# Turning the gate-up product of a routed expert on VectorE instead of TensorE

### Which function is being tuned?

```python
def _swiglu_ffn(x, wg, wu, wd):
    return jax.nn.silu(x @ wg) * (x @ wu) @ wd
...
top_w, top_i = jax.lax.top_k(probs, K)                       # K = 6 of E = 64 experts
...
for e in range(NS):                                          # NS = 2 shared experts, all rows
    shared = shared + _swiglu_ffn(x, sWg[e], sWu[e], sWd[e])
...
for e in range(E):                                           # D = F = 512
    routed = routed + _swiglu_ffn(x, Wg[e], Wu[e], Wd[e]) * gate[:, e:e + 1]
```

### What was edited?

VectorE transposes the product, in 32x32 blocks, straight from `hh` (or `hO`) in SBUF into `hT`; the TensorE transposes, and the copies out of PSUM behind them, go. `hT` becomes three buffers: two that alternate over the experts, and one for the overflow rows. A block transpose by VectorE puts other rows of the product on a partition than the transpose of TensorE did, and the down weights are loaded to match: partition p takes rows 4p to 4p+3 of the matrix, in one run of 8 KB, where it took two runs of 4 KB. The same is done in the path for experts with more than 128 rows.

```diff
-    m["hT"] = low[:, 1024:1536].rearrange("p (b n) -> p b n", b=2)
+    m["hT"] = [low[:, 1024:1280], low[:, 10528:10784], low[:, 1280:1536]]
...
             def load_down(slot, w):
-                sp.dma_start(dn[:, slot].rearrange("p (h c) n -> p h c n", h=2),
-                             w.rearrange("(h p c) n -> p h c n", h=2, c=2)).then_inc(s_wd[slot], 16)
+                sp.dma_start(dn[:, slot], w.rearrange("(p c) n -> p c n", c=DC)).then_inc(s_wd[slot], 16)
...
# ScalarE, step e
+                if e < NX:
+                    act.wait_ge(s_U, e + 1)
+                    if e >= 1:
+                        act.wait_ge(s_h, e)
+                    silu(0, bank[GU_BANK[e % 2]]).then_inc(s_sg, 1)
                 if e >= 1:
                     ov = act.snap(over[(e - 1) % 16], min_val=0, max_val=NX)
-                    act.wait_ge(s_hTp, e)
-                    hT_copy(0, bank[2]).then_inc(s_hT, 1)
-                if e < NX:
-                    act.wait_ge(s_U, e + 1)
-                    silu(0, bank[GU_BANK[e % 2]]).then_inc(s_sg, 1)
-                if e >= 1:
...
# VectorE
             def mult(o, in_bank):
-                return dve.tensor_tensor(hh[:, o, :].rearrange("p (c j) -> p j c", c=2), sg[:, o, :].rearrange("p (j c) -> p j c", c=2),
-                                         in_bank[:, HF:2 * HF].rearrange("p (j c) -> p j c", c=2), ALU.mult)
+                return dve.tensor_tensor(hh[:, o, :], sg[:, o, :], in_bank[:, HF:2 * HF], ALU.mult)
+
+            def turn(to, o):
+
+                for h in range(2):
+                    for tb in range(2):
+                        for a in range(2):
+                            at, at_h = 32 * (2 * h + a), 32 * (2 * h + tb)
+                            ins = dve.transpose(to[at:at + 32, :].rearrange("p (c t) -> p c t", c=DC)[:, :, 32 * tb:32 * tb + 32],
+                                                hh[at_h:at_h + 32, o, 128 * a:128 * a + 128].rearrange("p (i c) -> p c i", c=DC))
+                return ins
+
+            def turn_parts():
+                for h in range(2):
+                    for a in range(2):
+                        at = 32 * (2 * h + a)
+                        ins = dve.transpose(hT[2][at:at + 32, :].rearrange("p (c q t) -> p q c t", c=DC, q=2),
+                                            hO[32 * h:32 * h + 32, :, 128 * a:128 * a + 128].rearrange("p q (i c) -> p q c i", c=DC))
+                return ins
...
                 dve.wait_ge(s_sg, e + 1)
+                if e >= 1:
+                    dve.wait_ge(s_hT, e)
                 mult(0, bank[GU_BANK[e % 2]]).then_inc(s_h, 1)
+                dve.wait_ge(s_h, e + 1)
+                turn(hT[e % 2], 0).then_inc(s_hT, 1)
                 ov = dve.snap(over[e % 16], min_val=0, max_val=NX)
                 with dve.If(0 < ov):
                     hold(dve, "dve", o_sg, ov & UPTO)
-                    dve.tensor_tensor(hO.rearrange("p b (c j) -> p b j c", c=2), sgO.rearrange("p (b j c) -> p b j c", b=2, c=2),
-                                      bank[OV][CAP:CAP2, :].rearrange("p (b j c) -> p b j c", b=2, c=2), ALU.mult).then_inc(o_h, 1)
-                    hold(dve, "dve", o_hTp, ov & UPTO)
-                    dve.tensor_copy(hT[:, 1, :].rearrange("p (k b t) -> p b k t", k=DC, b=2),
-                                    bank[OV][:, 0:HF].rearrange("p (b k t) -> p b k t", k=DC, b=2)).then_inc(o_hT, 1)
+                    if e >= 1:
+                        dve.wait_ge(o_hT, e)
+                    dve.tensor_tensor(hO, sgO.rearrange("p (b n) -> p b n", b=2), bank[OV][CAP:CAP2, :].rearrange("p (b n) -> p b n", b=2),
+                                      ALU.mult).then_inc(o_h, 1)
+                    dve.wait_ge(o_h, e + 1)
+                    turn_parts().then_inc(o_hT, 1)
...
# TensorE, step e
                 if e >= 1:
                     ov = pe.snap(over[(e - 1) % 16], min_val=0, max_val=NX)
-                    pe.wait_ge(s_h, e)
-                    h_transpose(0, bank[2]).then_inc(s_hTp, 1)
...
                     gate_or_up(0, e % 2, slot, 0, bank[GU_BANK[e % 2]])
-                if e >= 1:
-                    with pe.If(0 < ov):
-                        pe.wait_ge(o_h, e)
-                        part_transpose(bank[OV]).then_inc(o_hTp, 1)
-                if e < NX:
                     pe.wait_ge(s_wu[slot], 16 * fill)
                     gate_or_up(0, e % 2, slot, 1, bank[GU_BANK[e % 2]]).then_inc(s_U, 1)
...
-                    down(0, last, bank[5]).then_inc(s_y, 1)
+                    down(hT[(e - 1) % 2], last, bank[5]).then_inc(s_y, 1)
```

More of the change, by code:

```diff
@@ L422, in gps_layer @@
         s_h = sem("s_h")
-        s_hTp = sem("s_hTp")
         s_hT = sem("s_hT")
@@ L429, in gps_layer @@
         o_h = sem("o_h")
-        o_hTp = sem("o_hTp")
         o_hT = sem("o_hT")
@@ L663, in _ @@
                         hold(sp, "sp", c_y, u + 1)
-                        for w, to in ((wg, gu[:, 0, 0]), (wu, gu[:, 0, 1])):
+                        for w, to in ((wg, gu[:, 0, 0]), (wu, gu[:, 0, 1]), (wd, dn[:, 0])):
                             sp.dma_start(to, w[bass.ds(e, 1)].rearrange("o (p c) n -> p (o c) n", c=DC)).then_inc(c_w, 16)
-                        for h in range(2):
-                            sp.dma_start(dn[:, 0, 2 * h:2 * h + 2],
-                                         wd[bass.ds(e, 1), h * HF:(h + 1) * HF].rearrange("o (p c) n -> p (o c) n", c=2)).then_inc(c_w, 16)
                 sp.wait_ge(s_routed, 1)
@@ L1009, in xgT_copy @@
                 return act.copy(xgT[:, b], bank[1][:, :].rearrange("p (c n) -> p c n", c=DC))
-            def hT_copy(o, out_bank):
-                return act.copy(hT[:, o, :], out_bank[:, 0:HF])
             def silu(o, out_bank):
@@ L1054, in _ @@
                         hold(act, "act", o_U, w & UPTO)
+                        if e >= 1:
+                            act.wait_ge(o_h, e)
                         act.activation(sgO, bank[OV][0:CAP, :], ACT.Silu).then_inc(o_sg, 1)
@@ L1065, in _ @@
                         hold(act, "act", s_U, u + NX + 1)
+                        hold(act, "act", s_h, u + NX)
                         silu(0, bank[GU_BANK[0]])
                         silu(1, bank[GU_BANK[1]]).then_inc(s_sg, 1)
-                        hold(act, "act", s_hTp, u + NX + 1)
-                        hT_copy(0, bank[2])
-                        hT_copy(1, bank[6]).then_inc(s_hT, 1)
                         hold(act, "act", c_y, u + 2)
@@ L1606, in _ @@
                         mult(1, bank[GU_BANK[1]]).then_inc(s_h, 1)
+                        hold(dve, "dve", s_h, u + NX + 1)
+                        turn(hT[0], 0)
+                        turn(hT[2], 1).then_inc(s_hT, 1)
                 for i in range(TOPK - 1):
@@ L1895, in xg_transpose @@
                 return ins
[L1897 to L1900, removed]
             def gate_or_up(o, b, slot, w, out_bank):
@@ L1917, in gate_and_up_part, with down @@
                 return ins
[L1919 to L1926, removed]
+            def down(turned, slot, out_bank):
                 for k in range(DC):
-                    lhs = hT[:, o, 128 * (k % 2) + 64 * (k // 2):128 * (k % 2) + 64 * (k // 2) + 64]
                     for h in range(2):
-                        ins = pe.matmul(out_bank[64 * h:64 * h + 64, 0:HF], lhs, dn[:, slot, k, h * HF:(h + 1) * HF],
+                        ins = pe.matmul(out_bank[64 * h:64 * h + 64, 0:HF], turned[:, 64 * k:64 * k + 64], dn[:, slot, k, h * HF:(h + 1) * HF],
                                         start=(k == 0), stop=(k == DC - 1), skip_group_check=True)
@@ L2003, in _ @@
                         pe.wait_ge(o_hT, e)
-                        down(1, last, bank[OV]).then_inc(o_y, 1)
+                        down(hT[2], last, bank[OV]).then_inc(o_y, 1)
                     pe.wait_ge(s_hT, e)
@@ L2031, in _ @@
                         hold(pe, "pe", s_xgT, u + NX + 1)
-                        hold(pe, "pe", c_w, (u + 1) * 64)
+                        hold(pe, "pe", c_w, (u + 1) * 48)
                         for o in range(2):
@@ L2036, in _ @@
                         ins.then_inc(s_U, 1)
-                        hold(pe, "pe", s_h, u + NX + 1)
-                        h_transpose(0, bank[2])
-                        h_transpose(1, bank[6]).then_inc(s_hTp, 1)
                         hold(pe, "pe", s_hT, u + NX + 1)
-                        down(0, 0, bank[5])
-                        down(1, 0, bank[OV]).then_inc(c_y, 1)
+                        down(hT[0], 0, bank[5])
+                        down(hT[2], 0, bank[OV]).then_inc(c_y, 1)
             pe.matmul(bank[0][0:1, 0:1], ident[:, 0:1], ident[:, 0:1], start=True, stop=True)
```

### What did one profiled run look like?

The page is one execution under the profiler, slowest core; times in us unless marked ns, Lnnn a source line. Parts: engine busy times, 40 slices in busy tenths (PEclk is TensorE's granted clock), DMA queues, the critical chain, the costliest instruction groups (busy, mean ns, idle before and its releaser), DMA issues. The chain is left out here.

```text
span 983.0 us, 21549 instructions
## 1 busy us (share of the span) xinstructions
PE 855.9 (87%) x7785; PEld 549.8 (56%) x7785; DVE 541.1 (55%) x1631; ACT 260.3 (26%) x578; POOL 284.4 (29%) x271
## 2 busy tenths in 40 slices
PE   2488887976676699999999899999999999999991
PEld 1244454633342686666566576667666666656660
DVE  7998999999789683332333333333333333333216
ACT  2112111212311432332322232332233222223230
POOL 5666443433101012222222222223222322222111
PEclk9689999989788699999999999999999999999996
DMA  8755687656489806999889999999987999999976
GB/s 284 267 181 174 221 266 231 211 188 202 138 217 392 343 17 241 339 350 377 337 289 363 379 389 413 397 364 402 381 333 289 401 413 388 380 379 361 409 271 260
DMA packets 76936, 300.76 MB, mean 306 GB/s; under 512 B 13730, under 2 KB 14119, under 8 KB 58548
## 3 DMA queue, kind: packets, MB, share of 16 engines
q1 hardware_dynamic: 57256, 254.21, 68.2%
q0 software_dynamic: 17280, 38.48, 12.0%
q10 hardware_dynamic: 2252, 6.06, 1.7%
HBM read 290.26 MB, written 26.62 MB: 322 GB/s over the span
## 5 line engine op out<-in xcount | busy, mean ns | idle before, releaser
L1905 PE MATMUL bank<-arena,low 128*64 128x256 f32 x2048 | 242.0, 385 | 0.9 <-issue 0.9
L1260 DVE TENSOR_TENSOR arena<-arena 128x288 f32 (+1 forms) x640 | 235.3, 445 | 13.5 <-POOL spare L723 4.4
L1905 PEld LDWEIGHTS bank<-arena,low 128*64 128x64 f32 x2048 | 140.1, 137 | 76.1 <-issue 13.5
L1742 PE MATMUL bank<-arena,multi 128*32 128x256 f32 x1584 | 119.9, 436 | 59.5 <-DVE arena L1260 59.4
L1930 PE MATMUL bank<-arena,low 128*64 128x256 f32 x1392 | 161.6, 379 | 1.1 <-ACT low L1012 1.1
L764 POOL DMA_INDIRECT low<-xr_d,idx x64 | 90.7, 1418 | 234.4 <-DVE place L1492 179.4
L768 POOL DMA_INDIRECT y_d<-low,place x64 | 67.4, 1053 | 258.3 <-ACT low L1019 179.3
L1930 PEld LDWEIGHTS bank<-arena,low 128*64 128x64 f32 x1392 | 100.2, 137 | 51.5 <-ACT low L1012 1.3
L1742 PEld LDWEIGHTS bank<-arena,multi 128*32 128x32 f32 x1584 | 59.8, 123 | 113.8 <-issue 46.9
L701 POOL DMA_INDIRECT arena<-xn_d,ssel x79 | 106.1, 1344 | 36.2 <-issue 21.8
L1019 ACT ACTIVATE low<-bank,gcol 64x256 f32<-64x256 f32 x174 | 81.8, 470 | 105.7 <-PE bank L1930 104.6
(11 more groups left out here) (224 smaller groups left out, 718.9 us busy)
## 6 DMA issues: line engine op xcount, KB each, us to landing
arena<-in_L_ffn_Wg_dram SPq DMA_DIRECT2D x64, 1024.0 KB, 10.2
arena<-in_L_ffn_Wu_dram SPq DMA_DIRECT2D x64, 1024.0 KB, 12.7
arena<-in_L_ffn_Wd_dram SPq DMA_DIRECT2D x64, 1024.0 KB, 10.3
arena<-in_edge_attr_dram SPq DMA_DIRECT2D x88, 256.0 KB, 4.9
arena<-y_d SPq DMA_DIRECT2D x5, 1250.0 KB, 7.0
sums_d<-arena ACTq DMA_DIRECT2D x18, 256.0 KB
arena<-sums_d SPq DMA_DIRECT2D x4, 896.0 KB
arena<-in_L_mix_W_qkv_dram SPq DMA_DIRECT2D x2, 1024.0 KB, 18.6
```

The costliest lines, as they stand in the source:

```text
L1260: return dve.tensor_tensor(prod[:, buf, 0:n, EXT * p:EXT * p + EXT], x1[b][:, 0:n, bass.ds(i1, EXT)], x2[b][:, 0:n, bass.ds(i2, EXT)], ALU ...
L1742: ins = pe.matmul(bank[2 * b + c // 2][at:at + 32, 256 * (c % 2):256 * (c % 2) + 256], pair[:, pairs, i, 32 * s:32 * s + 32], prod[:, buf, ...
L1905: ins = pe.matmul(out_bank[64 * h:64 * h + 64, w * HF:(w + 1) * HF], xgT[:, b, k, 64 * o:64 * o + 64], gu[:, slot, w, k, h * HF:(h + 1) * HF],
```

### How fast was the old version?

| | |
|---|---|
| time, median of 3 runs | 982.18 us (981.55 to 985.39) |
| span of the profiled execution | 983.0 us |
| PE (TensorE matmul) busy | 855.9 us, 87% |
| DVE (VectorE) busy | 541.1 us, 55% |
| ACT (ScalarE) busy | 260.3 us, 26% |
| bytes moved by DMA | 300.76 MB, mean 306 GB/s |
| weight loads Wg, Wu, Wd | 64 of 1024 KB each, landing 10.2, 12.7 and 10.3 us after issue (medians) |

### Did it help?

New time over old: 0.9748, so faster.

The kernel after takes 958.08 us (median of 4 runs, 955.47 to 960.6) against 981.87 us for the kernel before (median of 4 runs as well), a ratio of 0.9748 with a 95% interval of 0.9719 to 0.9778. The profiled execution took 955.47 us and has a span of 953.6 us.

The account below looks back on a forecast made before the run. The prediction took TensorE to bound the expert loop, with weight transfers as second limit. From 981.87 us, 31 us of TensorE's transposes go and 3 us of waits come back: 954 us, range 948 to 964.

Parts of the forecast that it names:

- the TensorE time taken out: Expert loop: product transposes gone, 0.34 us for each of 64 experts plus 0.39 us for 23 with overflow, 31 us together.
- the price of VectorE's transposes: Per expert, eight of 128 elements at 0.27 us, 2.2 us; with overflow four of 256 at 0.54 us, 2.2 us.
- the time taken off for waits: 3 us in all, for down matmuls waiting on overflow transposes and for waits on weights in a faster loop.
- The margin of the overflow product: Overflow steps: transposed product ready at 637.7 us, its matmuls starting near 637.8, nearly no margin, so some waits likely.
- the rings would absorb the higher demand: Weight loads: a shorter step wants 5% more; down weights landing in 12.3 us against about three steps of lead.
- The way to a slower end: Down matmuls: a 32x32 transpose over 0.7 us makes each wait about 1 us, near 1005 us; chance of slower 0.05.

### Why was the prediction nearly right, and what it mis-sized?

The forecast was 954 us, with a range of 948 to 964, against 981.87 us; 958.08 us came out. Its direction and mechanism held. Its main term, the TensorE time taken out, came out right as a sum of two parts that were each off; the price of VectorE's transposes and the time taken off for waits were too small.

The main cause: the loop over the experts runs at TensorE's pace, and the change takes TensorE's transposes of the product out of it. With those transposes put back, unread, and every other part of the change kept, the kernel took 983.11 us, as before (ratio 1.0003, 0.9975 to 1.0031), and its loop, from the first gate to the last up matmul, was 587.7 us instead of 558.0.

- **The sum of TensorE's time, right by luck in its parts.** The prediction took the start of the transposes to the start of the next matmuls (0.34 us a step for 64 experts, 0.39 us more for the 23 with overflow) and summed to 31 us. The loop without the transposes is 29.7 us shorter than with them (587.7 - 558.0). But a step without overflow became 0.28 us shorter, not 0.34 (31 of 40 such steps by 0.27 or 0.28), and the overflow transposes had lengthened a step by 0.55 us, not 0.39. In the kernel before, the down matmuls start 4.05 us after the gate matmuls in a step with overflow (634.44 to 638.49) and 3.50 us in one without (626.28 to 629.78). The difference is in what stands ahead of the transposes: the 16 gate matmuls take 1.88 us up to the overflow transposes, and half of 3.50 us where no transposes follow. 64 x 0.28 + 23 x 0.55 gives 31 us again. The busy times of single transposes would have misled: two of 290 ns overlap to 0.34 us.

From the timeline of TensorE in the kernel before:

```profile
626.28 3.67 PE L1905 MATMUL bank<-arena,low 128*64 128x256 f32 x32
629.78 1.90 PE L1930 MATMUL bank<-arena,low 128*64 128x256 f32 x16
...
638.49 1.89 PE L1930 MATMUL bank<-arena,low 128*64 128x256 f32 x15
```

- **The price of a VectorE transpose, too low.** The prediction scaled an elementwise operation of 512 elements in 1075 ns down to 0.27 and 0.54 us. The transposes took 404 ns (128 elements) and 636 ns (256): 3.2 us an expert by 8 x 404 ns, not 2.2, and 2.5 us with overflow. It scaled a fixed cost away: by those two sizes, a transpose has some 170 ns that don't depend on its length (2 x 404 - 636). VectorE had the room, so in the step without overflow this cost next to nothing. In 16 of the 23 steps with overflow the down matmuls start 0.13 to 0.41 us late, 2.6 us in all, and TensorE waits once behind the last expert, where nothing covers the transposes (2.5 us with half of the down weights left out).
- **The margin of the overflow product, right in size, again with luck.** Its transposes were forecast to end 0.1 us ahead of the down matmuls. In the step read here they end at 619.92 us and the matmuls start at 619.97, 0.13 us later than in a step without overflow. The product and its transposes were put at 1.09 + 2.2 us and took 0.69 + 2.58 us: the transposes were dearer than thought, and the product ahead of them, in a new layout, cheaper by as much.
- **The weights, mis-sized: 3 us were taken off for both kinds of wait, and the transfers alone took some 6, VectorE's late overflow transposes 2.6.** That the rings would absorb the higher demand was right inside the loop: after the change the down weights land in 18.8 us from 600 to 650 us, where it was 12.3, and no matmul in the loop waits for them. But here the rings only put the shortage off. The weights came to the end of the loop late, where the sum's 1250 KB terms join the queue, and the part behind the last up matmul grew from 25.5 to 31.0 us. TensorE waits 7.9 us there for the last down weights, and behind the wait, in which the granted clock fell to 0.50 (1.2 GHz), the last 16 down matmuls take 3.35 us instead of 1.90. With half of the down weights left out, the kernel after took 951.71 us (ratio 0.9669, 0.9626 to 0.9711), 6.4 us less, of which 4.0 us stand at the end in the traces (27.0 instead of 31.0); the kernel before, with the same half left out, 984.34 us, not less (1.0013, 0.9991 to 1.0035). So the change moved the kernel from one limit to where two limits meet. With 2.6 and 6.4 us in place of the 3 us, the forecast's sum would have been 960 us (981.87 - 31 + 9.0), 2 us above what was measured.
- **The 8 KB rows, no term in the sum.** The longer rows in which the down weights are loaded, alone on the kernel before, gave 983.25 us (0.9995, 0.9967 to 1.0024): nothing. Undone in the kernel after, 964.56 us, with 5.9 us of waits for down weights inside the loop. Here the rows, or the one transfer in place of two, paid only where matmuls wait for the queue.
- **The way to a slower end** (transposes over 0.7 us, each down matmul waiting about 1 us, near 1005 us) did not come about; the longest of the 128-element transposes took 456 ns. Its price does not follow from its own terms either: 64 waits of 1 us on top of 981.87 - 31 us give about 1015 us.

Changing the order in the queue did not recover the loss: with the first terms of the sum issued behind the last weights, the wait for weights fell from 7.9 to 1.1 us, VectorE's additions for the final sum started 9.0 us behind the last up matmul where it had been 7.0, and the time was 960.47 us, no better. What stays open: the execution whose trace was read is the fastest of the four of the kernel after (955.47 us), and no trace shows where the others spend up to 5 us more.

### What carries over to other kernels?

Price work taken off the bounding engine by the time between two fixed points around it, in a step with the work and in one without (4.05 and 3.50 us here); its own start to the next start gave 0.39 us where the step lost 0.55. Moving the work was a gain even though the new engine took some ten times as long (3.2 us on VectorE for 0.28 us of TensorE's step), as its result was ready nearly in time. Then ask what the faster loop demands of the next limit, and follow a growing landing time to the end of the loop: what the rings hid inside it was paid behind it here. A saving on an engine or queue for which nothing waits, as the longer rows by themselves, reads as nothing until another change makes something wait for it.

### What did the runs show of the hardware?

By its access pattern it wrote each element 128 places from the one before it; after the change its elements lie in unbroken runs. From the pages, the product of 256 before and after:

```profile
L1497 DVE TENSOR_TENSOR low<-low,bank 128x256 f32<-128x256 f32 x64 | 39.3, 614 | 101.4 <-ACT low L1015 101.4
```

```profile
L1487 DVE TENSOR_TENSOR low<-low,bank 128x256 f32<-128x256 f32 x64 | 26.8, 419 | 59.8 <-ACT low L1006 59.7
```

So the change gave VectorE back 0.2 us an expert, which had not been expected. The Trainium skill, Vector Engine (DVE) Microarchitecture Reference, section 5.2, says that a port keeps its full rate only for runs of two or more neighbouring 4-byte words that start on an 8-byte boundary, with some 1.7 to 2.5 ns per column where reads or writes hop at every element, against 1.04 ns. The rows agree: 256 further elements of the product cost 1.80 ns each where the writes hop ((1075 - 614) / 256) and 1.07 ns where nothing does ((692 - 419) / 256), and the transpose, whose reads hop, costs 1.8 ns each.

Over 100 us of the kernel after (580 to 680 us) the transfers moved 410 GB/s at full share:

```profile
580.00:680.00 100.00, 100.00 (x946) 69.67 (x944) 80.14 (x239) 29.84 (x63) 29.49 (x24) 1.00 1.01 410
```

The Trainium skill, DMA: Bandwidth & Descriptors, "Where 436 GB/s comes from", names 435 GB/s as the ceiling of the SBUF side and about 358 GB/s as what binds a transfer from HBM. This trace, of a program on one core, goes past the second figure and stays under the first.
